# First state-space chunk woven into the feed-forward stage, softplus moved to GpSimd and ScalarE, and expert scatters re-paced

### Which function is being tuned?

```python
# feed-forward end of the first block
x = _layernorm(query + attn_out, ln1_g, ln1_b)
ffn = jax.nn.gelu(x @ W1 + b1, approximate=False) @ W2 + b2
return _layernorm(x + ffn, ln2_g, ln2_b)
...
# state-space block, on x + its input normalised once more
xr = x @ in_proj_w + in_proj_b
x_in, res = (xr[..., :D_INNER], xr[..., D_INNER:])
xc = conv_b + sum((xp[:, k:k + l, :] * conv_w[k] for k in range(D_CONV)))   # xp: x_in padded
xc = jax.nn.silu(xc)
d_raw, Bm, Cm = jnp.split(xc @ x_proj_w + x_proj_b, 3, axis=-1)
delta = jax.nn.softplus(d_raw @ dt_proj_w + dt_proj_b)
dA = jnp.exp(delta[..., None] * A)
dBx = (delta * xc)[..., None] * Bm[:, :, None, :]
h = dA_t * h + dBx_t                       # a scan over the 64 rows, 16 states
y = jnp.einsum('bdn,bn->bd', h, c_t)
return (y + xc * D_skip) * jax.nn.silu(res) @ out_proj_w + out_proj_b
...
# mixtures of experts: rows are sorted by expert, multiplied tile by tile, and put back by token
h = jax.nn.relu(jnp.einsum('td,edf->etf', xs, W1) + b1[:, None, :])
out_e = jnp.einsum('etf,efd->etd', h, W2) + b2[:, None, :]
```

### What was edited?

State space: the front's steps move one place earlier, the excess of the softplus (`w - 1 - e`) goes from one VectorE instruction to a ScalarE copy and a GpSimd subtraction, the difference (`ln w - excess`) goes from VectorE to GpSimd, and the normalisation of the next chunk moves ahead of the first step on GpSimd. Seam: the normalisation, transposition, projections and half the convolution of chunk 0 are called from inside the last three feed-forward chunks, VectorE's clip from just behind them, and the feed-forward loop on TensorE is laid out differently; `pT`, which holds the hidden layer, gets another address, with an unused tile ahead of it. Experts: the zero rows of batch 1 are written while batch 0 is being read, and the remaining scatters go out with three of four stores, not with each.

```diff
@@ buffers
-            pT = sb("pT", [P, 2, BPT, HEADS * SEQ], stack=w)
...
+            beside_front = sb("beside_front", [P, 8 * CHUNK - 2], stack=w)
+            pT = sb("pT", [P, 2, BPT, HEADS * SEQ], stack=w)
@@ feed-forward, TensorE
-            TR = 6
+            TR = lambda c: 6 if isinstance(c, int) and c == 0 else 5
+            ahead = {}
...
+                    for part in before_down.get(c if isinstance(c, int) else None, ()):
+                        ahead["tensor"](pe, part)
                     pe.wait_ge(Z["h_ready"], FF * c + FF)
...
                     last.then_inc(Z["down_done"], 1)
+                    for part in past_down.get(c if isinstance(c, int) else None, ()):
+                        ahead["tensor"](pe, part)
+
+                before_down = {CHUNKS - 2: ("in_low",), CHUNKS - 1: ("conv_high",)}
+                past_down = {CHUNKS - 3: ("turn",), CHUNKS - 2: ("in_high",)}
                 turn(0, 0)
-                chunks(pe, chunk)
+                chunks_peeled(pe, chunk)
@@ feed-forward, ScalarE
+                past_root = {CHUNKS - 3: ("turned",), CHUNKS - 2: ("x_in", "res")}
@@ feed-forward, VectorE
                 second_norm(CHUNKS - 1)
+                ahead["vector"](dve, "clip")
                 close(CHUNKS - 1)
@@ feed-forward, GpSimd
+                    if isinstance(c, int) and c == CHUNKS - 3:
+                        ahead["gpsimd"](pool, "norms")
@@ state space, TensorE
-                table = {2: [(False, turn)],
-                         3: [(False, lambda c, q: project(c, q, (0, 1)))],
...
-                         10: [conv((0, 3))], 11: [(False, project_x)], 12: [(False, project_dt)]}
+                table = {1: [(False, turn)],
+                         2: [(False, lambda c, q: project(c, q, (0, 1)))],
...
+                         9: [conv((0, 3))], 10: [(False, project_x)], 11: [(False, project_dt)]}
...
-                convolve(0, 0, [(m, k) for m in (1, 0) for k in range(DCONV)])
+                convolve(0, 0, [(0, k) for k in range(DCONV)])
                 project_x(0, 0)
                 project_dt(0, 0)
@@ state space, ScalarE
                 def logarithm(c, q):
                     act.wait_ge(Z["w_ready"], c + 1)
...
+                    nc.scalar.activation(cf, wf, ACT.Copy, bias=-1.0).then_inc(Z["excess_ready"], 1)
+                    nc.scalar.activation(zf, wf, ACT.Ln).then_inc(Z["ln_ready"], 1)
...
-                front = ((2, evacuate), (3, x_in), (4, res), (10, x_conv), (11, d_raw), (12, split), (13, exponential),
+                front = ((1, evacuate), (2, x_in), (3, res), (9, x_conv), (10, d_raw), (11, split), (12, exponential),
                          (13, logarithm))
...
+                feed["root"](act, CHUNKS - 1)
+                for step in (x_conv, d_raw, split, exponential, logarithm):
                     step(0, 0)
-                    if step is x_in:
-                        feed["root"](act, CHUNKS - 1)
-                    if step is d_raw:
-                        feed["root"](act, CHUNKS)
+                feed["root"](act, CHUNKS)
@@ state space, VectorE
-                def excess(c, q):
-                    dve.wait_ge(Z["w_ready"], c + 1)
-                    w, e, o = (x[:].rearrange("p m n -> p (m n)") for x in (sp_w, sp_e, sp_c))
-                    nc.vector.scalar_tensor_tensor(o, w, -1.0, e, ALU.add, ALU.subtract).then_inc(Z["excess_ready"], 1)
-
                 def deltas(c, q):
-                    dve.wait_ge(Z["ln_ready"], c + 1)
-                    dve.wait_ge(Z["excess_ready"], c + 1)
+                    dve.wait_ge(Z["less_ready"], c + 1)
                     for m in range(HALVES):
-                        nc.vector.tensor_tensor(sp_w[:, m, :], zc[:, m, :], sp_c[:, m, :], ALU.subtract
-                                                ).then_inc(Z["less_ready"], 1)
-                    for m in range(HALVES):
-                        dve.wait_ge(Z["less_ready"], HALVES * c + m + 1)
                         last = nc.vector.scalar_tensor_tensor(delta[:, q, m, :], PS[:, B_DT[m], :], dtb[:, m:m + 1],
                                                               sp_w[:, m, :], ALU.add, ALU.max)
...
-                front = ((12, clip), (13, excess), (14, deltas))
+                front = ((11, clip), (14, deltas))
...
-                table[6] = [(True, finish)]
+                table[5] = [(True, finish)]
@@ state space, GpSimd
+                def excess(c, q):
+                    pool.wait_ge(Z["excess_ready"], c + 1)
+                    e, o = (x[:].rearrange("p m n -> p (m n)") for x in (sp_e, sp_c))
+                    nc.gpsimd.tensor_tensor(o, o, e, ALU.subtract)
+                    pool.drain()
+
+                def less(c, q):
+                    pool.drain()
+                    pool.wait_ge(Z["ln_ready"], c + 1)
+                    w, z, o = (x[:].rearrange("p m n -> p (m n)") for x in (sp_w, zc, sp_c))
+                    nc.gpsimd.tensor_tensor(w, z, o, ALU.subtract).then_inc(Z["less_ready"], 1)
+                    pool.drain()
...
-                front = ((11, split1), (12, split2), (14, inputs))
-                table = {n: [(False, step)] for n, step in front}
-                table[0] = [(False, norms)]
+                front = ((10, split1), (11, split2), (13, excess), (13, less), (14, inputs))
...
                 def chunk(c, q):
+                    if not is_last(c):
+                        norms(c + 1, 1 - q)
                     for n in range(DSTATE):
@@ experts, sync queue
-                    sp.wait_ge(Z["tab_ready"], base["tab_ready"] + b + 1)
-                    for e in range(EXPERTS):
...
+                for e in range(EXPERTS):
+                    zero_rows(0, e)
                 rows_there(0)
...
                     load(j, j % NIN)
+                    if NTB // 2 <= j < NTB // 2 + EXPERTS:
+                        zero_rows(1, j - NTB // 2)
                 rows_there(1)
@@ experts, GpSimd
+                left = iter(turns[first:])
                 for j in range(NT):
                     store(j, j % NIN)
-                    for g, k, c in turns[first + j:first + j + 1]:
-                        scatter(g, k, c)
+                    if j % 4 < 3:
+                        for g, k, c in islice(left, 1):
+                            scatter(g, k, c)
```

More of the change, by code:

```diff
@@ L1 @@
 from contextlib import ExitStack
+from itertools import islice
 import concourse.bass as bass
@@ L910, in turn @@
                     for k in range(TPC):
-                        last = nc.tensor.transpose(PS[:, TR, k * P:(k + 1) * P], x1s[:, q, k, :], ident[:])
+                        last = nc.tensor.transpose(PS[:, TR(c), k * P:(k + 1) * P], x1s[:, q, k, :], ident[:])
                     last.then_inc(Z["tr_done"], 1)
@@ L937, in evacuate @@
                     act.wait_ge(Z["tr_done"], c + 1)
-                    nc.scalar.activation(x1T[:], PS[:, TR, :], ACT.Copy).then_inc(Z["xT_ready"], 1)
+                    nc.scalar.activation(x1T[:], PS[:, TR(c), :], ACT.Copy).then_inc(Z["xT_ready"], 1)
                 def chunk(c, q):
@@ L950, in chunk @@
                         root(act, c - 1)
+                    for part in past_root.get(c if isinstance(c, int) else None, ()):
+                        ahead["scalar"](act, part)
+                past_root = {CHUNKS - 3: ("turned",), CHUNKS - 2: ("x_in", "res")}
                 prepare(act, 0, 0)
@@ L1089, in gpsimd @@
                 chunks_peeled(pool, chunk)
-            return dict(tensor=tensor, scalar=scalar, vector=vector, gpsimd=gpsimd, root=root,
+            return dict(tensor=tensor, scalar=scalar, vector=vector, gpsimd=gpsimd, root=root, ahead=ahead,
                         most_variance=most_variance, most_moments=most_moments,
@@ L1130, in run_slots, with tensor @@
                         step(c + 1, 1 - q)
-            def tensor(pe):
+            def tensor(pe, part=None):
                 def turn(c, q):
@@ L1192, in sres_free @@
                     pe.wait_ge(Z["sres_ready"], c + 1)
-                table = {2: [(False, turn)],
-                         3: [(False, lambda c, q: project(c, q, (0, 1)))],
[L1196 to L1199, removed]
-                         10: [conv((0, 3))], 11: [(False, project_x)], 12: [(False, project_dt)]}
+                table = {1: [(False, turn)],
+                         2: [(False, lambda c, q: project(c, q, (0, 1)))],
+                         3: [(False, lambda c, q: project(c, q, (2, 3)))],
+                         4: [(False, sres_free), (True, lambda c, q: project_out(c, q, (0, 1)))],
+                         5: [(True, lambda c, q: project_out(c, q, (2, 3))), conv((1, 0))],
+                         6: [conv((1, 1), (1, 2))], 7: [conv((1, 3), (0, 0))], 8: [conv((0, 1), (0, 2))],
+                         9: [conv((0, 3))], 10: [(False, project_x)], 11: [(False, project_dt)]}
                 def add_up(c, n):
@@ L1230, in chunk @@
```

(79 more changed lines are left out.)

### What does the profiler show before the change?

How to read it: one execution, slowest core, us unless ns; L and a number is a source line. 1 busy time by engine, 2 the same in 40 slices (tenths; PEclk the granted TensorE clock), 3 DMA queues, 4 the chain that set the end, 5 groups by cost and what they waited for, 6 DMA issues and landing times.

```text
span 1993.4 us, 55966 instructions
## 1 busy us (share of the span) xinstructions
PE 1632.2 (82%) x20443; PEld 1089.7 (55%) x20475; DVE 1338.7 (67%) x2809; ACT 969.2 (49%) x2251; POOL 774.9 (39%) x541
## 2 busy tenths in 40 slices
PE   4999997748878977887647889399999799997685
PEld 3777775513333432333246789267666566665675
DVE  5666666858999999999873444555555456667423
ACT  2555556647576666756324556144343233332443
POOL 0111114536676766676556635011111023232543
PEclk9999998979888988988958999699999899996798
DMA  5000030000000000000012222300001200000224
GB/s 138 18 13 16 16 103 1 1 0 0 0 1 1 0 0 0 0 0 0 0 46 71 73 59 56 98 16 15 13 16 42 68 2 0 0 0 18 69 60 115
DMA packets 91575, 57.17 MB, mean 29 GB/s; under 512 B 15880, under 2 KB 85379, under 8 KB 91456
## 3 DMA queue, kind: packets, MB, share of 16 engines
q1 hardware_dynamic: 80128, 40.87, 7.9%
q0 software_dynamic: 7168, 12.71, 2.0%
q10 hardware_dynamic: 4160, 2.10, 0.4%
HBM read 38.71 MB, written 19.01 MB: 29 GB/s over the span
## 4 chain that ended last, share of the span: by engine, by line
PE 60%; issue 11%; DVE 10%; POOL 5%; ACT 4%; DMA 3%; POOLq 3%; SPq 3%; DVEq 2%; ACTq 0%
PE PS L492 7%; PE PS L1208 6%; PE PS L529 4%; PE PS L1638 4%; PE PS L497 3%; PE PS L1627 3%; PE PS L536 3%; PE PS L519 3%; PE PS L1154 2%; DVE hs L1401 2%; PE PS L450 2%; POOL rows_by_expert L1898 2%; PE PS L546 2%; PE PS L393 2%; PE PS L470 2%
## 5 line engine op out<-in xcount | busy, mean ns | idle before, releaser
L841 POOL TENSOR_TENSOR qexp<-qT,mask 128x512 f32<-128x512 f32 (+1 forms) x96 | 127.3, 1326 | 718.6 <-DVE qT L638 458.4
L1460 POOL TENSOR_TENSOR hC<-hs,Cb 128x1024 f32<-128x1024 f32 x128 | 303.8, 2375 | 161.6 <-DVE hs L1401 116.0
L1401 DVE TENSOR_TENSOR_SCAN hs<-dA,PS 128x512 f32<-128x512 f32 x256 | 297.3, 1202 | 0.0
L1208 PE MATMUL PS<-hC,ident 128*128 128x512 f32 x512 | 270.5, 655 | 11.6 <-POOL hC L1460 9.0
L650 DVE TENSOR_REDUCE negm<-PS 128x8 bf16<-128x1024 f32 (+1 forms) x160 | 194.9, 1218 | 56.8 <-PE PS L450 53.2
L1303 ACT ACTIVATE dA<-delta,Aneg 128x504 f32<-128x504 f32 x256 | 167.9, 705 | 41.9 <-DVE delta L1359 41.4
L801 ACT ACTIVATE pT<-PS 128x512 f32<-128x512 f32 x192 | 107.5, 595 | 164.4 <-PE PS L497 103.0
L1394 DVE TENSOR_TENSOR PS<-u,PS 128x512 f32<-128x512 f32 x256 | 163.4, 683 | 16.5 <-PE PS L1220 13.7
L1208 PEld LDWEIGHTS PS<-hC,ident 128*128 128x128 f32 x512 | 104.0, 208 | 124.2 <-issue 100.5
L1638 PE MATMUL PS<-E_W,hT 128*128 x1024 | 142.3, 283 | 14.0 <-issue 11.3
L492 PE MATMUL PS<-qexp,kT 32*128 32x256 f32 x1024 | 145.0, 400 | 3.8 <-ACT pT L798 1.6
(11 more groups left out here) (281 smaller groups left out, 3389.9 us busy)
## 6 DMA issues: line engine op xcount, KB each, us to landing
xin<-rows_by_expert SPq DMA_DIRECT2D x128, 65.0 KB
ctxb<-in_ctx SPq DMA_DIRECT2D x64, 128.0 KB, 2.1
E_W<-in_ffn_W SPq DMA_DIRECT2D x32, 256.0 KB, 5.6
yb<-rows_by_token_U SPq DMA_DIRECT2D x16, 256.0 KB, 4.8
rows_by_expert<-zrows SPq DMA_DIRECT2D x32, 65.0 KB
X<-in_x ACTq DMA_DIRECT2D x4, 512.0 KB, 6.7
yb<-rows_by_token_V SPq DMA_DIRECT2D x8, 256.0 KB, 4.3
out<-X SPq DMA_DIRECT2D x8, 256.0 KB, 3.9
```

The source lines that it names most:

```text
L841: nc.gpsimd.tensor_tensor(qexp[:, p, 0:QN].rearrange("p (b h q) -> p b h q", b=BPT, h=HG), qT[:, p, :].rearrange("p (b q) -> p b q", b=BPT ...
L1208: last = nc.tensor.matmul(PS[:, B_Y[m], :], ident[:], hC[:, n % NX, m, :], start=n == 0, stop=n == DSTATE - 1)
L1401: nc.vector.tensor_tensor_scan(hs[:, n % NH, m, :], dA[:, n % NA, m, :, :].rearrange("p b q -> p (b q)"), PS[:, B_X + m, :], 0.0, ALU.mult ...
L1460: nc.gpsimd.tensor_tensor(hC[:, n % NX, :, :], hs[:, n % NH, :, :], Cb[:, n % 2, :].unsqueeze(1).to_broadcast([P, HALVES, CHUNK]), ALU.mul ...
```

### What were the times without the change?

| | before |
|---|---|
| median of 3 runs | 1999.67 us (1996.06 to 2000.34) |
| the profiled execution: its own time | 1995.71 us |
| its span | 1993.4 us |
| TensorE's granted clock, mean of the span | 0.911 |
| busy: TensorE / VectorE / ScalarE / GpSimd | 1632.2 / 1338.7 / 969.2 / 774.9 us |

### What happened to the run time?

The edit saved 1.7% of the run time.

| | before | after |
|---|---|---|
| median | 1999.41 us (1996.06 to 2000.34) | 1965.88 us (1963.50 to 1968.06) |
| ratio to before | | 0.9829, interval 0.9812 to 0.9847 |
| span of the profiled execution | 1993.4 us | 1961.7 us |
| busy: TensorE / VectorE / ScalarE / GpSimd | 1632.2 / 1338.7 / 969.2 / 774.9 us | 1626.6 / 1290.5 / 977.0 / 811.4 us |

What follows compares the result with a forecast made beforehand. In the state-space stage, nearly always busy VectorE and the chain from the last state steps to the next delta set the pace. Gains of 18 + 6 + 12 = 36 us, less 1 for overlap, gave 1965 us from 1999.7, range 1946 to 1985.

Steps and rivals of the forecast that it cites:

- 18 us in the state-space loop: State-space loop: the chain from the multiplication by C to delta shortens by 2.6 us a chunk, 18 us over seven.
- 6 us at the seam: Seam with the feed-forward stage: about 6 us remain of a 19.3 us serial front after what stays and the charges.
- 12 us in the expert stages: Expert stages: zero rows written earlier and scatters paced three in four save 12 us of waits for gathered rows.
- about a third: First expert stage: early zero rows and paced scatters remove about a third of TensorE's 32.3 us wait for gathered rows.
- a little: Second expert stage: early zero rows and paced scatters remove a little, within the 12 us for both stages.
- That saves 2.6 us a chunk: State-space loop: from multiplication by C to delta takes 9.0 us, with GpSimd doing the softplus subtractions, instead of 11.6.
- both slowed by GpSimd working beside them: State-space loop: the softplus's excess (2.98 us) and difference (two halves of 1.74 us) on VectorE are slowed by GpSimd.
- TensorE has little slack, and I charge 5 us for that: Seam: projections and half the convolution move to where TensorE has little slack, at a charge of 5 us.
- The extra softplus cost for chunk 0: Seam: ScalarE's extra pass and the slower difference on GpSimd cost 2 us more.
- The strongest way to the other side: GpSimd falls behind at steps 13 to 15, VectorE stands 7 us or more a chunk; the kernel ends at 2008 us.

### Why the total was right and its terms were not

The forecast was 1965 us, with gains of 18 us in the state-space loop, 6 us at the seam and 12 us in the expert stages; measured were 1965.88 us, by the stages of one execution each 11.4 in the loop, minus 4.1 at the seam, 21.3 in the expert tiles and 3.1 in stages that no edit touches. The total was right by luck: the errors cancelled.

The main cause of the measured gain is the early writing of the zero rows. By itself in the kernel before it gave 1982.31 us against 2002.23 (ratio 0.9896, 0.9861 to 0.9932): 20 us at the median, 14 to 28 by the interval, of the 33.5 us. Before, the sync engine's queue spent 7.99 us on eight zero-row transfers at the switch of batches and then waited for the last, 11 us in which no tile was loaded, and TensorE ran dry. The step that missed was its size. The prediction took "about a third" of TensorE's 32.3 us wait for gathered rows, and 8.7 us of it went (to 23.6 us), but the term counted "a little" for the second expert phase, where the same switch cost as much: with the zero rows alone the waits there fell from 11.2 to 5.3 us, and TensorE's busy time by 3.2 us at a granted clock of 0.94 instead of 0.92. Pacing the scatters, by itself, gave 0.4 to 7.8 us. On what a transfer costs beside its bytes, the Trainium skill ("DMA: Bandwidth & Descriptors", section "Anatomy of one DMA") says, for a transfer from GpSimd's queue, that a fixed cost of some 2 us lies mostly in the completion. These transfers came from the sync engine's queue; the chain of waits before shows 1.79 us for the last zero row, but the larger part, 7.99 us, was the queue's own time for eight issues.

In the loop the chain was priced well and its cause was named wrongly. The prediction said that GpSimd's three instructions of 2.36 us and the two writes of delta take 9.0 us from the multiplication by C to delta, and that VectorE turns the rest into a wait of 3.9 us; after, the chain took 8.65 us (698.85 to 706.09, plus 1.41) and VectorE waited 27.4 us in seven chunks, 3.9 each. Steps 13 to 15 became 19.8 us shorter over the seven chunks, where 18 were forecast for the loop; the other steps gave 8.4 us of it back in that execution (1.0 us in one with the same loop), a loss that the sum had no term for. The failing step is "That saves 2.6 us a chunk": it credited the move of the softplus to GpSimd, and it took what the end of the chunk saves for what the chunk saves. With the softplus put back on VectorE and the rest of the change kept, the kernel took 1962.68 us (ratio 0.9832 against 0.9829 with the move) and the loop 523.8 us instead of 528.9. What shortens the loop is that the front of the next chunk runs one step earlier, which with the softplus on VectorE saved 16.8 us at steps 13 to 15; moving the softplus added 3.0 there. The excess (`w - 1 - e`) then starts ahead of GpSimd's multiplication and takes 1.20 us instead of 2.98, and no longer waits 3.7 us in all for ScalarE: 16.2 us of VectorE time over seven chunks. That this makes up the 16.8 us is read from the traces; no run gave the excess its early start alone. The prediction had "both slowed by GpSimd working beside them" in its first term, and did not ask what the earlier slot does to that; its 1.74 us for each half of the difference (`ln w - excess`) is the mean of 0.66 us and 2.83 us, so only one of the halves was slowed. The instruction that starts second pays: 3.03 us for VectorE's when it began 0.39 us behind GpSimd's, 3.25 for GpSimd's (2.36 otherwise) when it began 0.16 us behind. The Trainium skill ("SBUF — State Buffer", section "Who interferes with whom") says that VectorE instructions with two SBUF inputs and GpSimd reads share a port pair that the first to issue holds throughout; by that rule VectorE's 1.20 us would begin at GpSimd's end, and the trace agrees, as 494.10 + 2.34 + 1.20 is 497.64 and the instruction ended at 497.52 us.

The earlier slot has a price that the prediction also passed over: the normalisation has to run ahead of a chunk's first step. With it put back behind, and all else kept, the kernel took 1998.66 us, as slow as before, since TensorE stood at the transposition with the sums that VectorE needs behind it. TensorE's wait there was 44.0 us in the loop, against 13.5 us with the normalisation ahead, and the step from a chunk's first to its second multiplication by C took 9.08 us, against 4.42 after and 4.56 before. Steps 13 to 15 stayed as short as in after. So the earlier front brings the gain at the end of the chunk, and the normalisation ahead, worth some 33 us to the kernel, keeps the earlier transposition from costing more than that at its start. The old slots with the normalisation ahead were not tried.

At the seam the step "TensorE has little slack, and I charge 5 us for that" failed. It charged for TensorE's work; the loss is a wait. TensorE came to the woven transposition 8.95 us before GpSimd had normalised, as GpSimd did two feed-forward steps first, and the granted clock fell to 0.50 in that idle stretch. With the normalisation put ahead of these two steps the stretch from the first feed-forward matmul to the first scan took 111.7 us instead of 124.6, 11.3 less than with the seam undone (123.0) and 8.8 less than before. The weaving is sound and was held up by the order on another engine; that the whole kernel gains by the fix (1959.82 us at the median) is not clear of the noise. The extra softplus cost for chunk 0 was 2.5 us or a little more with the seam undone (123.0 against 120.5) where 2 were charged; in the woven seam it did not show, as the stage took 124.5 us with the old softplus too.

The strongest way to the other side that the prediction named, GpSimd 7 us late in each chunk, did not come about: it was 3.9 us late.

### What carries over to other kernels?

A total can come out right over terms that are wrong in opposite directions: cut both traces into stages and compare term by term before a cause is believed, and when a change moves work to another engine and to another slot at once, test the two apart. When work is woven into the program of an in-order engine, compare the time at which its input is ready with the time at which the engine reaches it; a wait there holds up everything behind it, and TensorE's granted clock was down at 0.50 in this one. Housekeeping transfers in the queue that also prefetches belong well ahead of the point where they are needed.

### What did the runs show of the hardware?

Eight transfers of zero rows, with the loads of their addresses, held the sync engine's queue for 7.99 us, 1.0 us each; that is more than four times the 1.79 us that the last one then took to land.

Two instructions on VectorE and GpSimd that overlapped at their start were not both slowed: the one that began second took the loss, whichever engine it was (3.03 us for VectorE's against 1.20 when it began first, 3.25 us for GpSimd's against 2.36).

TensorE's granted clock was 0.50, its level of 1.2 GHz, from 384 to 389 us at the seam, where it stood idle. It was 0.53 again from 421 to 424 us, behind an idle stretch of 2.50 us, and the four matmuls of the projection of x took 3.64 us there against 1.97 before. In the kernel whose GpSimd normalised first the same idle stretch of 2.50 us lay ahead of these matmuls and the granted clock stayed at 1.00: that short wait by itself did not bring it down.
